# Bias term of the expert mixture: FP32 matmuls replaced by BF16 matmuls on split operands

## What was changed

Both operands of the `be2` term are split into three BF16 parts (the value rounded, the rest rounded, the rest of that). The shares are split on VectorE in iterations 7 to 11 of the loop into `parts`, four column blocks of 32: high, middle, low, high. `be2_diag` gets 128 rows (the diagonal four times, so 16 small loads in place of 8), and is split by ScalarE (iterations 6 and 10) and VectorE (iterations 8 and 12) into `part_rows` (128 rows: high, high, high, middle) and `part_rows2` (64 rows: low, middle). Eight BF16 transposes of 128 columns replace four FP32 ones of 64; the copy to SBUF is 128 x 1024 BF16 in place of 64 x 512 FP32; each group's FP32 matmul becomes two BF16 matmuls of 512 columns. GpSimd makes one more identity, in BF16.

```diff
-        be2_diag = sb("be2_diag", [2 * GT * E, GT * D])
+        be2_diag = sb("be2_diag", [P, GT * D])
+        part_rows = sb("part_rows", [P, GT * D], BF16)
+        part_rows2 = sb("part_rows2", [2 * GT * E, GT * D], BF16)
+        part_low = sb("part_low", [GT * E, GT * D], BF16)
+        parts = sb("parts", [P, GROUPS, 4, GT * E], BF16)
...
-            for n in range(2):
+            for n in range(4):
                 for i in range(GT):
                     row = (n * GT + i) * E
                     eng.dma_start(be2_diag[row:row + E, i * D:(i + 1) * D], A["L0_ffn_be2"]).then_inc(ld_be2, 16)
...
+            eng.affine_select(out=ident_b[:, :], in_=onesb[:, :], compare_op=ALU.is_equal, fill=0.0, base=0,
+                              pattern=[[-1, P]], channel_multiplier=1)
...
                 eng.wait_ge(s_share, 1)
-                for g in range(0, GROUPS, 2):
-                    t = eng.transpose(psX[0][0:2 * GT * E, g // 2 * P:(g // 2 + 1) * P],
-                                      shares[:, 0, g:g + 2, :, :].rearrange("p g i e -> p (g i e)"), ident[:, :])
+                to = psX[0][:, :].bitcast(BF16)
+                for g in range(GROUPS):
+                    t = eng.transpose(to[:, g * P:(g + 1) * P], parts[:, g, :, :].rearrange("p n e -> p (n e)"), ident_b[:, :])
...
-                t = mm(to, partsT[of, g // 2 * P:(g // 2 + 1) * P], be2_diag[of, :], True, g < 2)
+                mm(to, partsT[:, g * P:(g + 1) * P], part_rows[:, :], True, False)
+                t = mm(to, partsT[0:2 * GT * E, g * P:(g + 1) * P], part_rows2[:, :], False, g < 2)
...
-                copy(partsT, psX[0][0:2 * GT * E, :]).then_inc(s_shareT, 1)
+                copy(partsT, psX[0][:, :].bitcast(BF16)).then_inc(s_shareT, 1)
...
+            def bias_parts(n):
+
+                if n == 0:
+                    eng.wait_ge(ld_be2, 16 * 4 * GT)
+                    copy(part_rows[:, :], be2_diag[:, :]).then_inc(s_bias_part, 1)
+                else:
+                    eng.wait_ge(s_bias, 1)
+                    copy(part_rows[3 * GT * E:, :], be2_diag[3 * GT * E:, :])
+                    copy(part_rows2[GT * E:, :], be2_diag[GT * E:2 * GT * E, :])
+                    copy(part_low[:, :], be2_diag[0:GT * E, :]).then_inc(s_bias_part, 1)
...
+                if p == 6:
+                    bias_parts(0)
+                if p == 10:
+                    bias_parts(1)
...
-                eng.tensor_tensor(first, first, second_, ALU.add).then_inc(s_share, 1)
+                if k == 0:
+                    gat.up(eng.tensor_tensor(sh, sh, shares[:, 1, :, :, :].rearrange("p g i e -> p g (i e)"), ALU.add))
+                if k == 1:
+                    eng.tensor_copy(parts[:, :, 3, :], sh)
+                    gat.up(eng.tensor_copy(parts[:, :, 0, :], sh))
+                if k == 2:
+                    gat.up(eng.tensor_tensor(sh, sh, parts[:, :, 0, :], ALU.subtract))
+                if k == 3:
+                    gat.up(eng.tensor_copy(parts[:, :, 1, :], sh))
+                if k == 4:
+                    eng.tensor_tensor(parts[:, :, 2, :], sh, parts[:, :, 1, :], ALU.subtract).then_inc(s_share, 1)
+
+            def bias_less(n):
+
+                eng.wait_ge(s_bias_part, n + 1)
+                if n == 0:
+                    eng.tensor_tensor(be2_diag[:, :], be2_diag[:, :], part_rows[:, :], ALU.subtract).then_inc(s_bias, 1)
+                else:
+                    eng.tensor_tensor(part_rows2[0:GT * E, :], be2_diag[0:GT * E, :], part_low[:, :], ALU.subtract
+                                      ).then_inc(s_bias, 1)
...
-                if p == TAB_AT + 5:
-                    shares_added()
+                if 0 <= p - TAB_AT - 5 < 5:
+                    share_parts(p - TAB_AT - 5)
+                if p == 8:
+                    bias_less(0)
+                if p == 12:
+                    bias_less(1)
```

More of the change, by code:

```diff
@@ L90, in build @@
         ident16 = sb("ident16", [P, P], F16)
+        ident_b = sb("ident_b", [P, P], BF16)
         second = sb("second", [1, 2])
@@ L194, in build @@
         shares = sb("shares", [P, K, GROUPS, GT, E])
-        partsT = zero_rows[:, :, :].rearrange("p n r -> p (n r)")[0:2 * GT * E, 0:GROUPS * P].bitcast(F32)
+        partsT = zero_rows[:, :, :].rearrange("p n r -> p (n r)")[:, 0:GROUPS * P].bitcast(BF16)
         cnti = sb("cnti", [P, (LEVELS - 1) * E], I32)
@@ L419, in build @@
         s_ans = [signal(f"answer{n}") for n in range(NZ)]
-        s_rg = signal("gate_over_sd")
+        s_rg, s_bias, s_bias_part = (signal(n) for n in ("gate_over_sd", "bias_rows_less", "bias_rows_part"))
         s_word = [signal(f"words{n}") for n in range(NS)]
@@ L1073, in offset_sums @@
                 if g == 0:
-                    eng.wait_ge(ld_be2, 16 * 2 * GT)
+                    eng.wait_ge(s_bias, 2)
                     eng.wait_ge(s_shareT, 1)
@@ L1080, in offset_sums @@
                 to = offset_bank(g)[:, :]
-                of = slice(g % 2 * GT * E, (g % 2 + 1) * GT * E)
-                t = mm(to, partsT[of, g // 2 * P:(g // 2 + 1) * P], be2_diag[of, :], True, g < 2)
+                mm(to, partsT[:, g * P:(g + 1) * P], part_rows[:, :], True, False)
+                t = mm(to, partsT[0:2 * GT * E, g * P:(g + 1) * P], part_rows2[:, :], False, g < 2)
                 if g >= 2:
@@ L1769, in shares_, with share_parts @@
                 gat.up(t)
-            def shares_added():
-                first, second_ = (shares[:, k, :, :, :].rearrange("p g i e -> p g (i e)") for k in range(K))
+            def share_parts(k):
+                sh = shares[:, 0, :, :, :].rearrange("p g i e -> p g (i e)")
                 eng.wait_ge(q_gate, gat.n)
-                eng.tensor_tensor(first, first, second_, ALU.add).then_inc(s_share, 1)
+                if k == 0:
[16 more added lines that the diff above has]
+                                      ).then_inc(s_bias, 1)
             def weights(n, place):
```

## The computation

```python
h = jnp.einsum('td,edf->etf', xt, W1) + b1[:, None, :]
h = _layernorm(jax.nn.relu(h), g1, be1)
y = jnp.einsum('etf,efd->etd', h, W2) + b2[:, None, :]
y = _layernorm(jax.nn.relu(y), g2, be2)
gate = (jax.nn.one_hot(idx, E, dtype=x.dtype) * probs[..., None]).sum(axis=1)
out = jnp.einsum('te,etd->td', gate, y)
```

## The kernel as it stood

| what | value |
|---|---|
| time, median of 3 | 270.47 us |
| profiled execution | 270.13 us, span 268.4 us |
| busy over the span | PE 89%, DVE 86%, ACT 79%, POOL 71% |
| busy from 135 to 140 us | PE 5.00, DVE 5.00, ACT 4.90 us |
| busy from 248 to 268.4 us | PE 16.08, DVE 14.66, ACT 5.63 us |
| granted TensorE clock, 160 to 248 us | 1.00 |
| L721 in the chain that ended last, whole span | 15% |

### Its profile

One profiled execution on the slowest core, in us unless ns is written; L12 is line 12 of the kernel. 1 busy time (PEld: TensorE's weight loads), 2 busy tenths in 40 slices (PEclk: granted clock), 3 DMA queues, 4 the chain that ended last, 5 costly groups with the idle time before them and its releaser, 6 DMA issues.

```text
span 268.4 us, 10286 instructions
## 1 busy us (share of the span) xinstructions
PE 239.9 (89%) x2960; PEld 194.0 (72%) x2960; DVE 229.7 (86%) x1091; ACT 211.5 (79%) x795; POOL 190.6 (71%) x300
## 2 busy tenths in 40 slices
PE   1989779899888677679899999999999999999994
PEld 1564567777666434579899979999999999999330
DVE  0667986867689989689999988999999999999875
ACT  2465675789888888757999988999999999999700
POOL 8602277877757777775888888888888888878640
PEclk9997995899999759999999999999999999999999
DMA  6998398123425234354333443333315686772257
GB/s 159 313 299 295 91 271 279 51 89 92 139 82 136 83 91 99 84 119 94 84 90 67 89 82 81 73 72 75 84 33 142 155 155 141 149 143 86 68 187 233
DMA packets 48676, 34.56 MB, mean 129 GB/s; under 512 B 26871, under 2 KB 42743, under 8 KB 48620
## 3 DMA queue, kind: packets, MB, share of 16 engines
q1 hardware_dynamic: 38972, 22.80, 32.8%
q0 software_dynamic: 6592, 9.00, 12.7%
q10 hardware_dynamic: 3056, 2.11, 2.6%
HBM read 15.11 MB, written 12.02 MB: 101 GB/s over the span
## 4 chain that ended last, share of the span: by engine, by line
DVE 37%; issue 22%; PE 20%; ACT 9%; DMA 5%; DVEq 4%; SPq 1%; ACTq 0%
PE bank L721 15%; DVE vo L1873 8%; PE bank L725 4%; DMA w2f<-in_L_ffn_W 3%; DVE rs L1914 3%; DVE cx L1903 3%; DVE kq L1866 3%; DVE w2f L1653 3%; DVEq L1880 2%; DVE st L1891 2%; ACT ex L1175 2%; DVE mv L1897 1%; DMA wr<-in_L_ffn_Wr 1%; ACT xt L1198 1%; DVE topi L1573 1%
## 5 line engine op out<-in xcount | busy, mean ns | idle before, releaser
L679 POOL DMA_INDIRECT answers<-vo,words_of x71 | 70.6, 994 | 23.8 <-issue 19.4
L667 POOL DMA_INDIRECT slot_rows<-pay,pos x64 | 65.5, 1023 | 27.9 <-issue 18.5
L721 PE MATMUL bank<-kb_room,w1h 128*128 128x128 f16 x568 | 55.2, 219 | 1.7 <-issue 1.7
L725 PE MATMUL bank<-w2h,rh 128*128 x284 | 51.4, 219 | 1.6 <-ACT w2l L1122 1.6
L725 PE MATMUL bank<-rh 128*128 128x129 f16 x284 | 51.5, 220 | 0.0
L725 PE MATMUL bank<-w2l,rh 128*128 x284 | 51.4, 219 | 0.0
L721 PE MATMUL bank<-kb_room,w1l 128*128 128x128 f16 x284 | 51.2, 219 | 0.0
L1866 DVE SCALAR_TENSOR_TENSOR kq<-bank,rh 128x512 f16<-128x512 f32 x71 | 47.8, 673 | 0.1
L721 PEld LDWEIGHTS bank<-kb_room,w1h 128*128 x568 | 43.6, 98 | 2.6 <-issue 2.6
L1347 ACT ACTIVATE rh<-bank 128x512 f16<-128x512 f32 x71 | 41.1, 579 | 5.2 <-PE bank L721 4.2
L705 POOL DMA_DIRECT2D words_of<-slot_rows x71 | 40.8, 576 | 2.0 <-issue 1.8
(11 more groups left out here) (259 smaller groups left out, 601.7 us busy)
## 6 DMA issues: line engine op xcount, KB each, us to landing
x_tok<-in_x SPq DMA_DIRECT2D x8, 256.0 KB, 7.7
w1f<-in_L_ffn_W SPq DMA_DIRECT2D x2, 1024.0 KB, 8.8
pay<-pay SPq DMA_DIRECT2D x8, 256.0 KB, 3.3
w1f<-answers SPq DMA_DIRECT2D x8, 256.0 KB
w2f<-answers SPq DMA_DIRECT2D x8, 256.0 KB, 2.9
kb_room<-slot_rows SPq DMA_TRANSPOSE x71, 3.3
words_of<-slot_rows POOLq DMA_DIRECT2D x71, 1.0 KB
answers<-vo,words_of POOLq DMA_INDIRECT x71
```

The costliest lines, as they stand in the source:

```text
L667: eng.indirect_dma_start(slot_words, bass.IndirectOffsetOnAxis(ap=pos[:, g % 2, k, i:i + 1], axis=0), pay[g % 2][:, k, i, :].bitcast(U32), ...
L679: eng.indirect_dma_start(answers, bass.IndirectOffsetOnAxis(ap=words_of[:, j % NW, 0:1], axis=0), z[j % NZ], None).then_inc(s_ans[j % NZ], 16)
L721: return eng.matmul(dst, lhsT, rhs, start=start, stop=stop)
L725: return eng.matmul(dst, lhsT, rhs, start=start, stop=False, skip_group_check=True)
```

## Timing with the edit

Change in run time: +1.0%.

The kernel after takes 275.41 us (median of 6 runs, 273.24 to 278.38), the kernel before in the same series 270.62 us (269.94 to 273.71). The ratio is 1.0101, with a 95% interval of 1.0055 to 1.0148; on 270.5 us that is 2.7 us, between 1.5 and 4.0. The medians lie further apart than the ratio because the ratio leaves out the slowest runs, which had a lower mean TensorE clock granted (0.926 to 0.944 of full speed in the kernel after, 0.939 to 0.957 in the runs kept). The profiled execution took 272.01 us, its span 270.1 us against 268.4.

A forecast was written before the change was run, and what follows sets the result against it. TensorE, VectorE and ScalarE were taken as full in the loop, the last load as the limit after it. Loop growth of 2.4 us minus 1.1 at the end gave 1.3 slower, put at 1.0: 271.5 us, range 269.4 to 272.8.

The forecast's parts named there:

- VectorE's added passes cost their full distance: Loop iterations 6 to 12: five passes over the shares add 1.5 us, two subtractions of 512 columns add 1.2 us.
- ScalarE's three copies overlap with VectorE's additions and cost 0.4 us: Loop iteration 10: three copies of about 0.5 us each partly overlap with VectorE's additions, counted as 0.4 us together.
- the 3.5 forecast: Added work in iterations 6 to 12 on VectorE and ScalarE, wider copy of the turned shares included: plus 3.5 us.
- The fourth copy: One of ScalarE's four added copies in the loop, about 0.5 us long; no cost of its own was counted.
- The price of a copy: ScalarE's four added copies in the loop were taken to last about 0.5 us each.
- The copy of the turned shares: In the loop, the copy of 0.57 us doubles its columns and adds 0.4 us.
- Two groups in the loop give back 1.1 us: In the loop, two BF16 matmuls (0.45 us) replace an FP32 one (about 1.05 us); two groups save 1.1 us.
- The last load limits the end and about 1.1 us is gained: After the loop, TensorE saves 3.6 us, but the last loads land at 263.5 us, so about 1.1 us is gained.
- The way to a faster kernel that was named: At the end, stores leave sooner, so the last loads land earlier and the tail gives 2.3 us; faster had chance 0.22.
- The strongest way to a faster kernel: Split passes at half price, loop growing 0.6 us, and a tail giving 2.3 us: 268.8 us; faster had chance 0.22.

## Looking back

### Why the direction was right and the size was not

The forecast was 271.5 us, 1.0 slower. The measured ratio of 1.0101 means 2.7 us slower (1.5 to 4.0), and the stages from iteration 7 of the loop on add up to 3.2. Iterations are counted here from one start of VectorE's low part of relu, which comes once in each, to the next. The main cause is the work that splits the operands into BF16 parts, done by VectorE and ScalarE in a stretch of the loop where both are full. That splitting alone, added to the old kernel with its FP32 matmuls kept, lengthened iterations 7 to 22 by 4.2 us (28.7 to 32.9) and the kernel by a ratio of 1.0167 (1.0072 to 1.0263). The new matmuls without the splitting made that stretch only 0.5 us longer and the kernel 0.9935 of before (0.9874 to 0.9997).

- **VectorE's added passes cost their full distance: right.** Forecast were 1.5 us for five passes over the shares and 1.2 for two subtractions of 512 columns. In a run without ScalarE's three copies, the iterations that hold the passes (8 to 12) are 1.0, 0.5, 0.2, 0.3 and 0.6 us longer than before: 2.7 us.
- **ScalarE's three copies overlap with VectorE's additions and cost 0.4 us: wrong, and the step that failed.** Three copies of 0.5 us at a cost of 0.4 means that 1.1 us of them would be hidden. Leaving out the copies alone saved 1.45 us (33.40 to 31.95). ScalarE was busy 4.90 of 5 us before the change. The copies stand ahead of the small `square_mask` write, VectorE waited 1.42 us for it and had nothing else to do, because its next instruction in order was the waiting one. What can hide them is the one VectorE pass of the same iteration, and it is worth 0.34 us (the iteration was 1.85 us before, 2.19 with the pass and no copies). The copies take ScalarE 1.82 us from start to start; 1.85 + 1.82 = 3.67, and the iteration with both measured 3.70. So within that iteration the longer of the two additions counted, and the passes in other iterations hid nothing. Without the copies ScalarE waited 0.26 us for VectorE there, about the room that the pass gives. This is worked out from three iteration lengths; no run had the copies without the passes. This term explains 1.05 of the 1.2 us by which the loop's cost of 4.7 exceeded the 3.5 forecast.
- **The fourth copy, of 128 rows in iteration 6, was put at nothing without a word: near enough.** It cost 0.1 us (2.18 to 2.28), though it takes 0.52 from its start to the next. ScalarE had waited 0.29 us for VectorE just there, and that wait disappeared. Where ScalarE has a gap a copy is nearly free; where it has none the loop pays.
- **The price of a copy was somewhat low, and didn't depend on rows.** About 0.5 us each was taken; the 128-row copy lasts 0.61 us and those of 32 rows 0.63, and the three take ScalarE 1.82 us. The Trainium skill, "ScalarE: Activation LUTs" (What ACT_TABLE_LOAD costs), states 186 ns plus 0.833 ns per element of a row for an instruction without pointer operands, with 93 ns of overlap between neighbours. By it, an estimate, one copy of 512 columns lasts 186 + 427 = 613 ns, which the trace agrees with, and three come to 3 x (613 - 93) = 1.56 us, which it doesn't: these three started 0.64, 0.64 and 0.54 us before the next one, and only the last overlapped with its neighbour. The copy of the turned shares went from 0.57 to 1.00 us and lengthened its iteration by 0.5, where 0.4 was taken.
- **Two groups in the loop give back 1.1 us: right.** Iterations 22 to 26, which hold the two bias sums of the loop, fell by 1.04 us, and VectorE's idle time behind such a sum from 0.87 to 0.35 us.
- **The last load limits the end and about 1.1 us is gained: mechanism right, size too large.** After the loop VectorE waited 1.81 us for the loads of answers instead of for TensorE. TensorE was done 3.1 us sooner after iteration 70 (16.6 us before, 13.5 after; 3.6 was forecast), and 0.4 us of it arrived. In three other traces with BF16 sums and the stores left in place, the stretch from iteration 70 to the end was 20.8, 20.7 and 20.9 us, no shorter than the 20.4 before, so it isn't shown that the end gained anything. Even that 0.4 came with a last load issued 11.8 us after iteration 70, against 12.6 before. The forecast took 2.9 us from issue to landing, as the last two loads had before. In the new kernel they took 4.3, and 4.2 to 5.0 in those three traces: VectorE was ahead, and the first of three stores of 256 KB was issued 0.3 us after the load, where it had been 1.1 us. With those stores held back it took 3.3 us, though the kernel's end then came 1.4 us later. The way to a faster kernel that was named, stores that leave sooner so that the loads land earlier, worked the other way round: a faster TensorE brought the stores forward into the loads, which they then delayed. The Trainium skill, "DMA: Bandwidth & Descriptors" (Queues, rings and completion order), says that a DMA engine serves the rows it has work for in turn, packet by packet; by that rule a load shares the engines with stores on another queue, and the two traces (4.3 and 3.3 us) agree.

In sum the forecast was +3.5 - 1.1 - 1.1, rounded down to 1.0; measured was +4.7 - 1.0 - 0.4. Rounding down, on the guess that passes might be cheaper, took it further off. The strongest way to a faster kernel, cheap passes and an end that gives 2.3 us, failed on both halves.

What stays open: whether the loop's earlier start in the new kernel's trace (109.8 us, against 111.3) has anything to do with the change. Over seven traces it starts at 109.8 to 115.8 us, later where TensorE's granted clock was 0.86 instead of 1.00 from 60 to 85 us. Two traces with all of the added small loads and the clock 1.00 there start at 111.7 and 112.1. Also open is the difference between whole times and stages: without the three copies and the second subtraction the kernel was at most 0.9 us slower than before by its ratio, and 1.5 by its stages. The sizes above rest on one trace of each kernel.

### What to carry to other kernels

When every engine of a loop is full, price a cheaper matmul by what prepares its operands: here 4.2 us of casts, subtractions and copies bought 1.0 us in the loop. Go through the added work iteration by iteration: here an iteration grew by the larger of what its engines got, and additions in different iterations added up, since an engine kept waiting in one iteration had nothing else to do. Put single instructions where the trace shows the engine waiting: one copy there cost 0.1 us, three in a row without a gap 1.45. Before counting a gain at the end of a kernel, find the load that is next to limit it, and ask which stores a faster engine will send out beside it.

### What was not expected of the hardware

A copy or subtraction of 32 rows costs as much as one of 128: 0.63 against 0.61 us on ScalarE, 668 against 687 ns on VectorE for 512 columns. Three copies of 32 rows in a row on ScalarE took 1.82 us, with no overlap between one and the next, while the copy of 128 rows, 0.61 us long, started 0.52 us before its neighbour. The cast of 128 x 256 FP32 to BF16 on VectorE took 280 to 290 ns, and 0.19 to 0.21 us from start to start, against 411 ns and 0.33 us for a subtraction of that shape. Two loads of 256 KB took 3.3 us from issue to landing with the stores held, and 4.2 to 5.0 in four traces with three stores of 256 KB issued within 0.6 us of them.
